# The causal mask of an attention stage added by VectorE in PSUM instead of by a product of TensorE

### What is the reference?

```python
qw, kw, vw = layernorm(x) @ Wq + bq, ctx @ Wk + bk, ctx @ Wv + bv      # 16 heads of 32
logits = einsum('bqhd,bkhd->bhqk', qh, kh) / sqrt(32)
logits = where(tril, logits, -inf)                                   # the causal mask
attn   = softmax(logits)
x      = x + einsum('bhqk,bkhd->bqhd', attn, vh).reshape(...) @ Wo + bo
x      = x + recurrence(layernorm(x))
x      = x + experts(layernorm(x))
```

### What does the change do?

The identity and the mask in bfloat16, their copies and the 128 products with them are gone. Ahead of each step's row maxima VectorE adds the float32 mask, in place in PSUM, to the last 128 columns of both heads in one instruction, and waits for it with `step`.

```diff
-        identb = sb("identb", [P, P], bf16)
-        maskb = sb("maskb", [P, P], bf16)
...
-            nc.gpsimd.tensor_copy(identb[:, :], ident).then_inc(consts_b, 1)
-            nc.gpsimd.tensor_copy(maskb[:, :], mask).then_inc(consts_b, 1)
...
                 if v >= 3:
                     dve.wait_ge(at_exp, 2 * (v - 2))
+                own_block = ps[:, 2 * (v % 2):2 * (v % 2) + 2, q * P:n]
+                step(nc.vector.tensor_tensor(own_block, own_block, mask.rearrange("p (o n) -> p o n", o=1).broadcast_to([P, 2, P]), ALU.add))
                 step(nc.vector.tensor_reduce(mx[:, v % 3, :], ps[:, 2 * (v % 2):2 * (v % 2) + 2, 0:n], AX.X, ALU.max))
...
-                    mm(ps[:, bank, 0:n], qst[u % 2][:, 2 * hp + h, q * P:(q + 1) * P], kst[u % 2][:, 2 * hp + h, 0:n],
-                       start=True, stop=True)
-
-                    last = mm(ps[:, bank, q * P:n], identb[:, :], maskb[:, :], start=False, stop=True, skip_group_check=True)
+                    last = mm(ps[:, bank, 0:n], qst[u % 2][:, 2 * hp + h, q * P:(q + 1) * P], kst[u % 2][:, 2 * hp + h, 0:n],
+                              start=True, stop=True)
                 last.then_inc(at_s, 1)
...
-            pe.wait_ge(consts_b, 2)
             scores(0)
```

More of the change, by code:

```diff
@@ L203, in perceiver_layer @@
         ln_stat, ln_sqrt, ln_xn, ln_tr, ln_xT = (sem(n) for n in ("ln_stat", "ln_sqrt", "ln_xn", "ln_tr", "ln_xT"))
-        v_mm, v_out, kq_mm, kq_hi, kq_lo, kq_st, consts_b = (
-            sem(n) for n in ("v_mm", "v_out", "kq_mm", "kq_hi", "kq_lo", "kq_st", "consts_b"))
+        v_mm, v_out, kq_mm, kq_hi, kq_lo, kq_st = (
+            sem(n) for n in ("v_mm", "v_out", "kq_mm", "kq_hi", "kq_lo", "kq_st"))
         kq_ld = [sem(f"kq_ld{j}") for j in range(2)]
```

### Where does the old version spend its time?

One profiled execution on the slowest core, in us unless ns is written; L12 is line 12 of the kernel. 1 busy time (PEld: TensorE's weight loads), 2 busy tenths in 40 slices (PEclk: granted clock), 3 DMA queues, 4 the chain that ended last, 5 costly groups with the idle time before them and its releaser, 6 DMA issues.

```text
span 992.0 us, 15239 instructions
## 1 busy us (share of the span) xinstructions
PE 894.0 (90%) x6184; PEld 507.5 (51%) x6184; DVE 364.0 (37%) x780; ACT 290.0 (29%) x613; POOL 39.6 (4%) x50
## 2 busy tenths in 40 slices
PE   4899949999899999797968999999989999998995
PEld 3455526555654444346436646645445444665663
DVE  2666626776743665577511011011111111101014
ACT  2455515566625577634100110011100101000000
POOL 0000000000000000000300000000000000000005
PEclk9999969999999999899979999999999999999998
DMA  9734244445990000333599999999999999999965
GB/s 361 226 82 128 65 128 107 128 128 140 406 378 1 0 1 0 147 146 131 228 383 427 424 426 400 425 426 375 428 427 427 422 429 427 426 426 429 425 286 170
DMA packets 46329, 271.33 MB, mean 274 GB/s; under 512 B 6192, under 2 KB 10800, under 8 KB 32560
## 3 DMA queue, kind: packets, MB, share of 16 engines
q1 hardware_dynamic: 38064, 259.55, 66.5%
q0 software_dynamic: 2240, 7.34, 2.1%
q10 hardware_dynamic: 5952, 3.41, 1.1%
HBM read 246.17 MB, written 24.12 MB: 272 GB/s over the span
## 4 chain that ended last, share of the span: by engine, by line
PE 56%; DMA 19%; DVE 13%; ACT 6%; issue 2%; SPq 2%; POOL 1%; DVEq 0%; ACTq 0%; POOLq 0%
DMA ring<-in_ru 14%; PE ps L1533 12%; PE ps L1462 8%; PE ps L1548 7%; PE ps L1223 5%; PE ps L1448 4%; PE ps L1195 3%; PE ps L1260 3%; PE ps L1292 3%; PE ps L1308 2%; PE ps L1272 2%; DMA qst<-kq_parts 2%; DMA kq_parts<-k_lo 2%; PE ps L1324 1%; DMA kq_parts<-q_lo 1%
## 5 line engine op out<-in xcount | busy, mean ns | idle before, releaser
L1533 PE MATMUL ps<-ring,xeT 128*32 128x256 f32 (+1 forms) x1600 | 196.2, 470 | 12.4 <-DMA ring<-in_ru 7.5
L1533 PEld LDWEIGHTS ps<-ring,xeT 128*32 128x32 f32 (+1 forms) x1600 | 70.1, 122 | 109.5 <-issue 82.8
L1462 PE MATMUL ps<-xT,w_shared 128*128 128x256 f32 x512 | 116.7, 381 | 0.0
L1462 PEld LDWEIGHTS ps<-xT,w_shared 128*128 128x128 f32 x512 | 97.7, 191 | 26.3 <-issue 14.1
L1548 PE MATMUL ps<-ring,heT 128*32 128x128 f32 (+1 forms) x1600 | 96.8, 312 | 0.5 <-DVE heT L1146 0.5
L1057 DVE TENSOR_TENSOR rows<-zero,ps 128x256 f32<-128x256 f32 x32 | 13.5, 421 | 210.7 <-ACT zero L656 210.7
L1195 PE MATMUL ps<-xT,wp_s 128*128 128x512 f32 x192 | 83.3, 592 | 0.8 <-ACT xT L502 0.8
L1548 PEld LDWEIGHTS ps<-ring,heT 128*32 128x32 f32 (+1 forms) x1600 | 68.4, 120 | 29.3 <-issue 8.7
L816 DVE TENSOR_REDUCE mx<-ps 128x2 f32<-128x256 f32 (+3 forms) x64 | 52.6, 822 | 71.9 <-PE ps L1275 71.8
L1272 PE MATMUL ps<-kst,qst 128*128 128x128 f32 (+3 forms) x128 | 53.4, 477 | 20.3 <-DMA qst<-kq_parts 19.1
L561 ACT ACTIVATE pr<-ps,nmx 128x128 f32<-128x128 f32 (+3 forms) x128 | 66.8, 533 | 13.0 <-DVE nmx L817 13.0
(11 more groups left out here) (209 smaller groups left out, 1003.7 us busy)
## 6 DMA issues: line engine op xcount, KB each, us to landing
ring<-in_rg SPq DMA_DIRECT2D x32, 2048.0 KB, 16.3
ring<-in_ru SPq DMA_DIRECT2D x32, 2048.0 KB, 21.0
ring<-in_rd SPq DMA_DIRECT2D x32, 2048.0 KB, 12.7
kst<-kq_parts SPq DMA_DIRECT2D x32, 256.0 KB, 4.6
qst<-kq_parts SPq DMA_DIRECT2D x32, 256.0 KB, 4.1
xs_sorted<-zero SPq DMA_DIRECT2D x22, 256.0 KB, 4.5
wp_s<-in_WpT SPq DMA_DIRECT2D x1, 3072.0 KB, 11.0
xe<-xs_sorted POOLq DMA_DIRECT2D x12, 256.0 KB, 8.5
```

Source lines behind the costliest of these rows:

```text
L1462: last = mm(ps[:, up_bank(m), 256 * half:256 * half + 256], w[:, k, c * P:(c + 1) * P], xT[:, k, tokens], start=(k == 0), stop=(k == KD - 1))
L1533: last = mm(ps[g * size:(g + 1) * size, bank, 0:width], xeT[:, k, r:r + size], w[:, k, g * width:(g + 1) * width], start=(k == 0), stop=(k ...
```

### What were the times without the change?

| what | value |
|---|---|
| time, median of 3 | 995.8 us |
| the profiled execution's own time | 993.61 us, its span 992.0 us |
| mean granted TensorE clock | 0.971 of full speed |
| TensorE matmul busy over the span | 894.0 us (90%), 6184 instructions |
| VectorE busy | 364.0 us (37%), 780 instructions |
| ScalarE busy | 290.0 us (29%) |
| products with the mask (line 1275) | 128, first at 45.0 us, last at 268.2 us |
| row maxima (line 816) | 64, first at 45.5 us, last at 268.5 us |

### Did it help?

Run time stayed within half a per cent, down by 0.29%.

The changed kernel took 993.32 us (median of 9, 990.75 to 995.86) against 995.57 us (median of 9): ratio 0.9971, 95% interval 0.9959 to 0.9982. It is faster by 2.2 us (0.3%), a third of the 6.3 us that were forecast.

What follows compares the result with a forecast made beforehand. The prediction took TensorE's nearly unbroken chain of waits to bound the attention. Removing products saves 9.0 us, additions ahead of the bank's emptying cost 2.7 us: 6.3 us less, 989.5 us, between 985.0 and 995.5.

Steps and rivals of the forecast that it cites:

- the 2.7 us forecast: Attention, VectorE's addition before the bank is emptied: 0.45 us on the chain in each of six units, 2.7 us cost.
- most of these additions should stay off the chain: Attention: scores are made one step ahead, so most of VectorE's 64 additions (28.8 us of work) fit its 71.8 us idle.
- the sum: Whole attention: 9.0 us gained from products minus 2.7 us for additions, 6.3 us less in all.
- the 9.0 us forecast: Attention, TensorE's chain: 128 mask products removed at 0.07 us each, 9.0 us saved.
- The way to the other side that was named: VectorE nearly full at unit turns: 0.45 us reaching the chain in half of 64 steps costs 14.4 us; slower: 0.13.

### Why was the prediction partly right?

**The direction and the main place were right.** The forecast said that TensorE's chain loses 128 products with the mask, and that VectorE's 64 additions mostly fit into its idle time but for one a unit, ahead of the emptying of the bank that the next projection needs. In the steady part, at a granted clock of 1.00, a unit of the kernel before took 27.13 us; without products and without additions 26.11 us, with both 27.82 us, after the change 26.73 us. The gap ahead of the projection went from 0.96 to 1.44 us, and the addition alone at this place made it 1.44 us too, while additions at all others left it at 0.97 us. The measured 993.32 us lies in the stated range of 985.0 to 995.5 us, whose upper end stood for additions that reach the chain in some more steps; this is what happened.

**The main cause of the small gain: the additions cost 5.1 to 5.8 us, twice the 2.7 us forecast, and eat most of what the products gave.** With the additions put into the kernel before, its products kept, it took 1001.18 us against 995.41 us (the 95% interval of the ratio gives 4 to 9 us); with them taken out of the changed kernel, so that nothing is masked, 988.18 us against 993.32 us. Between the profiled executions of the kernel before and of the one with the additions put in, the attention grew by 5.3 us, at nearly the same clock in most of its stretches.

**The step that failed is "most of these additions should stay off the chain": one addition in each of six units was counted, 0.45 us each.** The price was right (0.47 us at the turn from one unit to the next) and the places were too few, for VectorE's idle time was counted over the whole attention: 71.8 us against 28.8 us of work. It doesn't lie where it is needed.
- Within a unit a second bank is emptied behind an addition and a maximum, that of the heads, and TensorE's product with the values now waits for it: 0.17 us a unit.
- In the unit behind TensorE's longest wait for a transfer (15.65 us before, 15.21 us after), the projection of the queries waits 0.40 us for VectorE, and the unit gained nothing: 27.11 us before, 27.10 us after. With the additions put in and the products kept it took 28.17 us.
- In the stretch without a projection two units ahead VectorE is busy 92% of the time after the change, and TensorE waits 0.89 us for one of its copies. There the sum had 16 x 0.07 = 1.1 us of gain and no cost; it went from 23.47 to 23.91 us at the same granted clock of 0.93, a loss of 0.44 us. With the additions put in and the products kept it took 24.43 us at the same clock.
- With the emptying put ahead of the maxima, so that the gap at the turn is gone, the kernels with additions and with products took 987.88 and 988.25 us, and a unit 26.14 and 26.11 us: TensorE then waits 0.59 us for VectorE at the next projection, VectorE's row at the turn has become the bound, and the change is worth nothing beyond the noise there.

**The gain from the products was a little smaller than the 9.0 us forecast**: 7.2 us with no additions around (995.41 to 988.18 us), 7.9 us with them (1001.18 to 993.32 us), and in a steady unit 1.02 to 1.09 us for 16 products, 0.064 to 0.068 us each. The 0.07 us read from the chain of waits was the right row; an instruction's own 230 ns would have given 29 us. The Trainium skill says in "Perfetto Trace Analysis", section "Identifying the Most-Contended Engine", that a matmul's busy share is not a good measure of how close a kernel is to its roofline, because pipelined instructions look smaller in the trace. In this trace the busy time misleads as well, but the other way: 29.6 us of it in the attention were worth 7 to 8 us.

**The way to the other side that was named was half true.** VectorE's row is full at a unit's turn, as that sentence said, but the additions reached the chain with 5.1 to 5.8 us, as much as 11 to 13 additions of 0.45 us, not 32.

**What stays open.** Up to the first copy of the heads the additions cost 1.67 us; 0.46 us of it is a longer wait for the first exponentials and 0.47 us the turn, and the rest isn't placed. The last unit went from 21.52 to 22.01 us in the two profiles, with a granted clock of 0.92 before and 0.84 after. With the additions put in and the products kept it took 21.44 us at 0.92: the additions cost nothing there at that clock, so the loss goes with the lower clock, as far as single executions can show it. The whole times scatter by more than the change is worth (990.75 to 995.86 us for the changed kernel), and costs taken from them are uncertain by 2 to 3 us; a steady unit repeats within 0.01 us in a profile where it was read twice (26.74 and 26.73 us).

### What carries over to other kernels?

Idle time of a helper engine, summed over a stage, tells whether work fits and not whether it is free: look for what the bottleneck engine waits for behind the new work in the helper's own order, here each emptying of a bank that stands behind a row maximum. Price a removed matmul by what it adds to the chain of waits, not by its duration, and check stretches in which the filler work of the bottleneck engine is missing by themselves, since another engine may set the pace there. Where one instruction of eight makes most of the loss, a mixture can do better: with the products kept in the last step of each unit alone a steady unit took 26.47 us against 26.73 us, and the kernel 990.05 us where the kernel before took 996.56 us beside it. The intervals of the two ratios, 0.9943 (0.9921 to 0.9965) and 0.9971 (0.9959 to 0.9982) for the whole change, overlap, so in the whole time the lead of the mixture isn't shown.

### What was unexpected?

The granted clock fell to the lower of its two levels at different places in different executions, and this moves the time by nearly as much as the change does. These are windows of the first unit's stretch, from the first row maxima to the first copy of the heads (from:to, length, then busy us with instructions of TensorE, its weight loads, VectorE, ScalarE, GpSimd, then the granted clock, the DMA share and GB/s), in the kernel before:

```profile
45.48:83.21 37.73, 35.58 (x228) 21.84 (x228) 23.81 (x66) 20.18 (x65) 0.00 (x0) 0.95 0.43 112
```

and in the kernel before with the filled bank emptied ahead of the row maxima:

```profile
45.94:81.03 35.09, 33.90 (x228) 21.03 (x228) 23.89 (x66) 20.20 (x65) 0.00 (x0) 1.00 0.46 121
```

The same 228 matmuls took 2.64 us less, of which the move explains some 1.0 us (what it takes off a steady unit); the rest goes with a clock of 1.00 in place of 0.95. After the change, TensorE had been busy for 0.63 us of the 2.5 us ahead when the clock fell; over the next 2.5 us it was 0.59 of full on average:

```profile
45.00:47.50 2.50, 0.63 (x4) 0.52 (x4) 1.78 (x5) 0.77 (x4) 0.00 (x0) 1.00 0.33 88
47.50:50.00 2.50, 2.40 (x5) 1.33 (x6) 2.33 (x10) 1.26 (x7) 0.00 (x0) 0.59 0.78 230
```

The clock fell again with TensorE busy throughout the stretch from the last copy of the heads to the next addition of the output product. TensorE had waited 1.52 us just ahead of it; in the kernel before it had waited 1.96 us there, and yet the clock was 1.00 in this stretch, which took 4.47 us (281.06 to 285.53). After the change:

```profile
279.24:285.42 6.18, 6.18 (x17) 2.95 (x15) 1.60 (x5) 1.07 (x2) 0.00 (x0) 0.72 0.99 419
```

It cost 1.71 us there, in an execution that took 995.86 us where the median is 993.32 us. Whether a kernel's own pauses of TensorE decide how often this happens was not tried.
